# Cross attention with 32 queries by four sets of key blocks on the partitions, and the turn of the probabilities moved to VectorE

**Trace summary.** How to read it: one execution, slowest core, us unless ns; L and a number is a source line. 1 busy time by engine, 2 the same in 40 slices (tenths; PEclk the granted TensorE clock), 3 DMA queues, 4 the chain that set the end, 5 groups by cost and what they waited for, 6 DMA issues and landing times. The chain is left out here.

```text
span 3002.1 us, 56132 instructions
## 1 busy us (share of the span) xinstructions
PE 2788.8 (93%) x24053; PEld 2233.1 (74%) x24056; DVE 1646.2 (55%) x3356; ACT 1200.9 (40%) x1887; POOL 114.8 (4%) x102
## 2 busy tenths in 40 slices
PE   6999898999599999999999999999999978679987
PEld 3444777789478888888888888888888866657864
DVE  4332533657645555554555455555555478874487
ACT  2121222345344434443344344433444231725675
POOL 0000200210200000000000000000000013010000
PEclk9999999999799999999999999999999989789988
DMA  7987111458621101111011101110111010014300
GB/s 255 312 302 249 46 34 37 149 202 269 216 75 48 34 26 37 48 34 37 26 48 41 41 15 48 48 34 18 45 48 37 30 47 15 24 43 162 119 15 28
DMA packets 150406, 250.87 MB, mean 84 GB/s; under 512 B 23296, under 2 KB 79616, under 8 KB 149904
## 3 DMA queue, kind: packets, MB, share of 16 engines
q1 hardware_dynamic: 140944, 222.12, 22.8%
q10 hardware_dynamic: 6656, 16.78, 1.7%
q0 software_dynamic: 2560, 8.39, 0.8%
HBM read 223.14 MB, written 24.12 MB: 82 GB/s over the span
## 5 line engine op out<-in xcount | busy, mean ns | idle before, releaser
L91 PE MATMUL xa_J<-xa_c_hi,xa_wk_hi 128*128 128x402 f32 x1024 | 365.4, 357 | 6.1 <-ACT xa_kT L2237 4.8
L2349 DVE CUSTOM_DVE_ANT_0 xa_pr<-xa_S,xa_m 128x402 f32<-128x402 f32 x512 | 271.1, 572 | 165.9 <-PE xa_S L2498 165.9
L92 PE MATMUL xa_J<-xa_c_lo,xa_wk_hi 128*128 128x402 f32 x1024 | 355.0, 347 | 0.0
L93 PE MATMUL xa_J<-xa_c_hi,xa_wk_lo 128*128 128x402 f32 x1024 | 354.9, 347 | 0.0
L91 PE MATMUL xa_J<-xa_wv_hi,xa_c_hi 128*128 128x512 f32 (+1 forms) x832 | 335.6, 403 | 0.0
L2237 ACT ACTIVATE xa_kT<-xa_J,cl_bk 128x402 f32<-128x402 f32 x256 | 151.7, 593 | 458.9 <-PE xa_J L93 458.9
L92 PE MATMUL xa_J<-xa_wv_lo,xa_c_hi 128*128 128x512 f32 (+1 forms) x832 | 327.6, 394 | 0.0
L93 PE MATMUL xa_J<-xa_wv_hi,xa_c_lo 128*128 128x512 f32 (+1 forms) x832 | 327.5, 394 | 0.0
L2376 DVE TENSOR_TENSOR cl_v<-xa_J,cl_bv 128x512 f32<-128x512 f32 (+1 forms) x208 | 143.5, 690 | 263.3 <-PE xa_J L93 225.6
L2253 ACT ACTIVATE xa_pr<-xa_pr,xa_nm 128x1608 f32<-128x1608 f32 x128 | 208.6, 1632 | 94.9 <-DVE xa_nm L2365 94.9
L91 PEld LDWEIGHTS xa_J<-xa_c_hi,xa_wk_hi 128*128 128x128 f32 x1024 | 193.3, 189 | 68.0 <-ACT xa_kT L2237 44.7
(11 more groups left out here) (513 smaller groups left out, 5388.5 us busy)
## 6 DMA issues: line engine op xcount, KB each, us to landing
bl_rows<-in_ctx SPq DMA_DIRECT2D x40, 1024.0 KB, 9.2
main_x<-in_ctx_cols SPq DMA_DIRECT2D x192, 201.0 KB, 3.0
bl_cols<-in_ctx_cols SPq DMA_DIRECT2D x24, 1024.0 KB, 10.8
moe_raw<-in_L_ffn_routed_w SPq DMA_DIRECT2D x45, 512.0 KB, 4.5
main_qoT<-in_L_ffn_w ACTq DMA_DIRECT2D x32, 512.0 KB, 3.9
main_x<-in_ctx_cols SPq DMA_DIRECT2D x64, 197.5 KB, 2.7
main_qoT<-in_L_attn_W SPq DMA_DIRECT2D x16, 512.0 KB, 3.5
routed_in<-main_qoT SPq DMA_DIRECT2D x1, 7680.0 KB, 22.4
```

Of the source, the lines that this page charges most:

```text
L91: pe.matmul(out, w_hi, x_hi, start=first, stop=False)
L92: pe.matmul(out, w_hi, x_lo, start=False, stop=False)
L93: return pe.matmul(out, w_lo, x_hi, start=False, stop=last)
L2349: nc.vector.tensor_tensor_reduce(out=pr[:, r, ks], in0=S[:, r, 0:KG], in1=m[:, ks], scale=1.0, scalar=NEVER, op0=ALU.add, op1=ALU.max, acc ...
```

**Timings so far.**

| what | value |
|---|---|
| median of 3 runs | 3000.08 us (2997.08 to 3004.58) |
| the profiled execution | 3003.78 us, span 3002.1 us |
| PE busy | 2788.8 us (93%) |
| DVE busy | 1646.2 us (55%) |
| ACT busy | 1200.9 us (40%) |
| 1400 to 1500 us: PE, DVE, ACT busy | 100.00, 52.76, 40.15 us |
| same stretch, granted TensorE clock | 1.00 |
| first and last maximum over keys (L2365) | 886.6 and 2411.7 us |
| context group of 402 keys, issue to landing | 201.0 KB, 3.0 us |
| mask, issue to landing | 100.1 KB, 2.9 us |

**Computes.**

```python
B, S, D, H = (4, 1024, 512, 16)
HD = D // H
q = split_heads(queries @ Wq + bq)
k = split_heads(keys @ Wk + bk)
v = split_heads(values @ Wv + bv)
scores = jnp.einsum('bhqd,bhkd->bhqk', q, k) / jnp.sqrt(jnp.float32(HD))
scores = jnp.where(mask, jnp.float32(-1000000000000000.0), scores)
attn = jax.nn.softmax(scores, axis=-1)
ctx = jnp.einsum('bhqk,bhkd->bhqd', attn, v)
ctx = ctx.transpose(0, 2, 1, 3).reshape(b, sq, d)
return ctx @ Wo + bo
```

**Modification.** A tile of scores now has four sets of key blocks by 32 queries as its rows: set c holds key blocks c, c+4, c+8, ... of 32 keys each, 416 columns. Four heads by 64 queries ("quad" w) make eight such tiles. Because 32 queries stand against blocks of 32 keys, VectorE's transpose of 32 x 32 blocks, in place in SBUF, gives the operand that `result` wants. A query's maximum and sum are now spread over four partitions: the maxima are transposed over TensorE, reduced, and transposed back, and the sums go through a matmul with a matrix of ones where the query is the same. The exponentials (32 for a batch element, 416 keys each, instead of 8 of 1,608) and the multiplication by the inverse (32 of 416) are ScalarE's. The mask is loaded in the new layout, in runs of 32 bytes. The order of the work on all engines is written anew.

```diff
 def load_mask(self, sp, b):
-        for i in range(2):
-            sp.dma_start(self.m8[SEQ * i:SEQ * i + SEQ, :], self.mask[b, 0]).then_inc(self.mask_loaded, 16)
+        whole = KQ - QB
+        for c in range(4):
+            at = slice(QB * c, QB * (c + 1))
+            for h in range(2):
+                runs = self.mask[b, 0, QB * h:QB * (h + 1), 0:4 * whole].rearrange("q (n c k) -> c q n k", c=4, k=QB)[c]
...
# ScalarE
-                def exp(b, u, r):
-                    act.wait_ge(max_ready, HG * (2 * b + u) + r + 1)
-                    nc.scalar.activation(pr[:, r, :], pr[:, r, :], ACT.Exp, bias=nm[:, r:r + 1],
-                                         accum_out=rs[:, r:r + 1]).then_inc(exp_done, 1)
-                def copy_turned(b, g, i):
...
+                def exps(w, i0, i1):
+                    act.wait_ge(nm_ready, w + 1)
+                    for i in range(i0, i1):
+                        now = pieces(w, i // HG, i % HG)
+                        nc.scalar.activation(now, now, ACT.Exp, bias=nm[:, i:i + 1], accum_out=rs[:, i:i + 1]).then_inc(exp_done, 1)
+                def normalise(w):
+                    act.wait_ge(inv_ready, w + 1)
+                    for i in range(2 * HG):
+                        now = pieces(w, i // HG, i % HG)
+                        nc.scalar.activation(now, now, ACT.Copy, scale=ri[:, i:i + 1]).then_inc(scaled, 1)
+                def probabilities(w):
+                    exps(w - 1, 0, 4)
+                    keep_key(w, 2)
+                    exps(w - 1, 4, 6)
+                    keep_key(w, 3)
+                    exps(w - 1, 6, 8)
# VectorE
-                def normalise(b, u, r):
-                def copy_turned(b, g, i):
+                def largest(w):
+                    dve.wait_ge(max_out, w + 1)
+                    nc.vector.tensor_reduce(gmax[:], X.rearrange("i (c q) -> i q c", c=4)[:, None, :, :].to_broadcast([2 * HG, 4, QB, 4]),
+                                            AX.X, ALU.max, negate=True).then_inc(gmax_ready, 1)
+                def keep_largest(w):
+                    dve.wait_ge(max_back, w + 1)
+                    nc.vector.tensor_copy(nm[:], Y).then_inc(nm_ready, 1)
+                def inverse(w):
+                    dve.wait_ge(summed, w + 1)
+                    nc.vector.reciprocal(ri[:], Z).then_inc(inv_ready, 1)
+                def turn(w, i0, i1):
+                    for i in range(i0, i1):
+                        now = pieces(w, i // HG, i % HG)
+                        dve.wait_ge(scaled, 2 * HG * w + i + 1)
+                        nc.vector.transpose(now, now).then_inc(turned, 1)
...
+                    turn(w, 0, 2)
+                    largest(w + 1)
+                    turn(w, 2, 4)
+                    keep_largest(w + 1)
+                    turn(w, 4, 8)
+                    keep_values(b, 4 if last else 5)
+                    inverse(w + 1)
+                    masks(w + 2, 0)
+                    keep_values(b, 5 if last else 6)
+                    masks(w + 2, 1)
# TensorE
-                def turn(b, g):
...
+                def scores(w, h):
+                    pe.wait_ge(k_stored, 4 * w + 4)
+                    for r in range(HG):
+                        hs = slice(HEAD * r, HEAD * (r + 1))
+                        wait_after(pe, masked, 2 * HG * w + HG * (h - 1) + r + 1)
+                        for c in range(4):
+                            last = pe.matmul(S[QB * c:QB * (c + 1), r, 0:KQ].rearrange("p (n k) -> p n k", k=QB), qoT[hs, g, q0:q0 + QB],
+                                             key_blocks[hs, c], start=True, stop=True)
+                        last.then_inc(scored[r], 1)
+                def send_max(w):
+                    pe.wait_ge(masked, 2 * HG * (w + 1))
+                    wait_after(pe, inv_ready, w)
+                    pe.transpose(X, mx[:], ident[:]).then_inc(max_out, 1)
+                def spread_max(w):
+                    pe.wait_ge(gmax_ready, w + 1)
+                    pe.transpose(Y, gmax[:].rearrange("i c q -> i (c q)"), ident[0:2 * HG, 0:2 * HG]).then_inc(max_back, 1)
+                def sums(w):
+                    pe.wait_ge(exp_done, 2 * HG * (w + 1))
+                    pe.matmul(Z, same[:].rearrange("p c i -> p (c i)"), rs[:], start=True, stop=True).then_inc(summed, 1)
...
+                    key_tile(w + 2, 0)
+                    send_max(w + 1)
+                    key_tile(w + 2, 1)
+                    spread_max(w + 1)
+                    key_tile(w + 2, 2)
+                    key_tile(w + 2, 3)
+                    value_tile(b, 4 if last else 5)
+                    sums(w + 1)
+                    scores(w + 2, 0)
+                    value_tile(b, 5 if last else 6)
+                    scores(w + 2, 1)
```

More of the change, by code:

```diff
@@ L2021 @@
 KP = 4 * KG
+QB = SEQ // 2
+KQ = KT * QB
+RUNS = 4
+MASK_DMAS = 11
 VS = KT + 2
@@ L2110, in load_mask @@
     def load_mask(self, sp, b):
-        for i in range(2):
-            sp.dma_start(self.m8[SEQ * i:SEQ * i + SEQ, :], self.mask[b, 0]).then_inc(self.mask_loaded, 16)
+        whole = KQ - QB
[3 more added lines that the diff above has]
+                runs = self.mask[b, 0, QB * h:QB * (h + 1), 0:4 * whole].rearrange("q (n c k) -> c q n k", c=4, k=QB)[c]
+                sp.dma_start(self.m8[at, h, 0:whole].rearrange("q (n k) -> q n k", k=QB), runs).then_inc(self.mask_loaded, 16)
+        for c, w in ((0, QB), (1, QB), (2, 1)):
+            at, j0 = slice(QB * c, QB * (c + 1)), 4 * whole + QB * c
+            rest = self.mask[b, 0, :, j0:j0 + w].rearrange("(h q) j -> q h j", h=2)
+            with self.nc.allow_non_contiguous_dma(reason="the last keys"):
+                sp.dma_start(self.m8[at, :, whole:whole + w], rest).then_inc(self.mask_loaded, 16)
     def load_first(self, sp):
@@ L2125, in group_keys, with cross_attention_stage @@
     return min(KG, KEYS - j * KG)
[L2128 to L2141, removed]
+def cross_attention_stage(nc, loads, qoT, ident, Wo):
     LAST = BATCH - 1
+    QUADS = BATCH * GR
     with ExitStack() as ctx:
@@ L2164, in cross_attention_stage @@
-        CLEARED = 3
+        turned, o_made, o_stored = (s.sem(n) for n in ("turned", "o_made", "o_stored"))
+        CLEARED = 5
         def low_count(b, j, k):
             return KC * (4 * b + j) + k + 1
[L2169 to L2183, removed]
@@ L2185, in bank, with order, place, key_place @@
-        def bank(b, unit):
-            return (len(J_UNITS) * b + J_UNITS.index(unit)) % 2
-        TURNED_IN = (T[:, 0], S[:, 0], S[:, 1], S[:, 2], S[:, 3], T[:, 1], T[:, 0])
+        def order(b):
+            return FIRST_UNITS if b == 0 else LAST_UNITS if b == LAST else J_UNITS
+        def place(b, unit):
+            return len(J_UNITS) * b + order(b).index(unit)
+        def key_place(w, j):
+            return place(w // GR, ("k", w % GR, j))
         def value_slot(b, n):
             return (KT * b + n) % VS
+        def pieces(w, h, r):
+            return pr[:, w % RUNS, h, r, :]
@@ L2256, in copy_turned @@
-                def copy_turned(b, g, i):
[L2257 to L2267, removed]
+                def high_out(k):
+                    act.wait_ge(wo_loaded, 16)
+                    act.wait_ge(k_made, 4 * QUADS)
+                    split_hi(nc, wk_hi[:, k, :], loads.wo_raw[:, k, :]).then_inc(wo_hi_ready, 1)
@@ L2281, in _ @@
-                    if b:
[L2282 to L2297, removed]
@@ L2324, in _ @@
-                for r in range(HG):
-                    exp(LAST, 1, r)
-                for g in (2, 3):
-                    for i in range(0, TG, 2):
-                        copy_turned(LAST, g, i)
-                    keep_result(LAST, g)
+                        highs(b, 3, 0, 2)
+                        keep_result(w - 4)
+                        keep_key(w, 0)
+                        highs(b, 3, 2, 4)
+                        keep_result(w - 3)
+                        keep_key(w, 1)
@@ new lines, in _ @@
+                        probabilities(w)
+                        keep_result(w - 2)
+                        widen_mask(b)
+                        normalise(w - 1)
+                    keep_key(w + 1, 0)
+                    keep_key(w + 1, 1)
+                    probabilities(w + 1)
+                    if b:
+                        keep_result(w - 1)
+                    normalise(w)
+                    keep_key(w + 2, 0)
+                    keep_key(w + 2, 1)
+                    probabilities(w + 2)
@@ new lines, in _ @@
+                    normalise(w + 1)
+                    keep_key(w + 3, 0)
+                    keep_key(w + 3, 1)
+                    if b < LAST:
+                        highs(b + 1, 0)
+                        highs(b + 1, 1)
+                    probabilities(w + 3)
+                    normalise(w + 2)
+                    if b < LAST:
+                        highs(b + 1, 2)
+                for k in range(KC):
+                    high_out(k)
```

(223 more changed lines are left out.)

324 lines of the change are left out of this document (90 added, 234 removed).

**Predicted.** TensorE was taken as the bound: 98.4 - 11.6 + 3 + 5 = 94.8 us an element, 3.6 us less; 16 elements give 58 us, the stage's end some 5 us more, so 2940 us, range 2865 to 3045 us.

**After the run.** Run time went down by 3.6%.

The changed kernel takes 2892.95 us (median of 4 runs, 2888.87 to 2893.63) against 3000.43 us for the kernel before: 107.5 us less, a ratio of 0.9638 with a 95% interval of 0.9622 to 0.9655. The profiled execution has a span of 2891.1 us against 3002.1 us.

What follows compares the result with a forecast made beforehand.

Steps and rivals of the forecast that it cites:

- the turns: TensorE's 26 transposes per four heads, four times a batch element: removing them saves 2.9 us each, 11.6 us an element.
- The price of the exchanges: On TensorE, twelve small exchanges of maxima and sums an element, estimated at 0.25 us each: 3 us added.
- the scores: TensorE's score matmuls in the new layout: claimed to keep their work, with no time added.
- the wait: TensorE waiting for the softmax, from the maximum's return to the matmul of the sums: 1 to 2 us a quad, 5 an element.
- Lengths: Softmax operations: an exponential of 416 keys 0.56 us plus 0.19 for its sum, a block transpose on VectorE 0.85 us.
- Count: TensorE work to fill the softmax wait: only two key tiles and a value tile, about 7.2 us.
- Place in VectorE's queue: The maximum first passes behind block transposes on VectorE, 0.85 us each, before the exponentials can start.
- the ends: End of the stage, where value tiles are kept back to cover the last softmax: some 5 us more saved.
- base of 98.4 us: Time of one batch element in the kernel before, from which the forecast subtracted: about 98.4 us.
- The mask: Mask load in short 32-byte runs: claimed to delay the context load behind it a little, with no size given.
- ScalarE's and VectorE's sums: Total work an element rises to about 60 us on ScalarE and about 70 on VectorE; neither binds.
- The strongest way to the slower side: Exchange of maxima and sums over three engines costs 12 us an element, not 5: about 3050 us; chance of slower 0.27.

**Why the prediction was right in direction and range, and short by 47 us.**

The prediction was 2940 us, with 2865 to 3045 us as its range. Measured were 2892.95 us.

**The main cause of the gain is TensorE's time set free by the turns, as forecast.** The prediction took TensorE to be the bound and priced four turns of 26 transposes at 11.6 us an element. By starts in the trace before, one turn ran from 1406.49 us to the next key tile at 1409.31, 2.82 us, 11.3 us for four. With as many idle transposes put back into the changed kernel it took 3070.77 us (one run), 177.8 us more or 2.78 us for each of 64. So without that relief the change would have cost about 67 us against the kernel before.

**The price of the exchanges was about right.** The prediction had 3 us an element for twelve small matmuls and transposes, an estimate of 0.25 us each with no row behind it. By the starts of the matmuls around them, sending the maxima costs 0.11 us, spreading them 0.35 us (the key tile behind starts 0.42 us after its forerunner instead of 0.18, and its second matmul 0.29 us on instead of 0.18) and the sums 0.1 us to 0.3 us, 0.2 on average: about 0.67 us a quad, 2.7 us an element. The prediction took the scores to stay at their cost; eight tiles of 32 matmuls take 0.91 us to the next start, where eight of 16 took 0.86, 0.4 us more an element.

**The step that failed is the wait: the prediction counted 1 to 2 us a quad, 5 us an element, for the chain from the maximum's return to the matmul of the sums.** The trace of the changed kernel has 0.2 us once an element on that link. TensorE's real wait is another: up to 2.1 us once an element, where the first result stands right behind the last value tile and VectorE must first copy that tile; the prediction had no term for it. With this result placed later the kernel took 2865.65 us, 27.3 us or 1.8 us an element less, and TensorE was busy all of 1400 to 1500 us.

The estimate of the chain was wrong in three ways. The first is priced by runs, the other two by counts and starts in the traces (no run took the results away or put transposes in front of the maximum):

- *Lengths.* An exponential with its sum was taken as 0.56 + 0.19 = 0.75 us and a block transpose as 0.85 us. In the trace they have 0.631 + 0.188 us and 0.576 us, but they follow one another every 0.63 us and about 0.53 us, since each starts before the one ahead has ended. (Nor do the lengths before give 0.56 us: 1632 ns for 1,608 elements and 593 ns for 402 make 0.605 us for 416.) With small operations added until the pace was about 0.75 and 1.02 us, the kernel took 2912.86 us, 18 us more by the ratios, give or take 7. So the lengths account for about 1.2 us an element.
- *Count.* The prediction gave TensorE two key tiles and a value tile, 7.2 us, to fill the chain in every quad (four heads by 64 queries). That holds for two quads of four: 1442.84 us (maximum back) to 1450.27 us (sums) is 7.4 us. In the other two a result of 1.66 us lies between: 1402.17 to 1411.28 us is 9.1 us. In the run just named the sums waited in 30 of 60 quads, the two an element without a result. Two of the four waits of 1 to 2 us fall away by this, an estimated 2.5 us of the 5.
- *Place in VectorE's queue.* The prediction let the maximum pass behind block transposes on VectorE first. In three quads of four it does not: VectorE stood idle for it in 47 of 60, and in one of these the first exponential began at 1443.44 us, 0.6 us after the maximum's return had begun at 1442.84. The eighth sum was read by 1449.54 us, so the chain took 6.7 us, less than TensorE's 7.4. In the fourth quad eight casts of the next context stood in front of the exponentials on ScalarE: the maximum's return began at 1468.32 us, the first exponential at 1469.58, and the last read ended at 1475.64, right before the sums at 1475.76. With the lengths as long as supposed or longer, the two quads without a result waited 0.6 and 0.8 us (8.04 and 8.24 us from return to sums instead of 7.43 and 7.44), 1.4 us instead of 2.5. The difference, an estimated 1.1 us, is left to this step. With 1.2, 2.5 and the 0.2 us that remained, it makes up the 5.

That the time fell inside the range owes something to luck. Had TensorE met no wait at all, 98.4 - 11.6 + 3 = 89.8 us an element and 5 us for the ends would have given about 2857 us, under the range. The wait for the value copy, which the prediction did not have, made up part of the one it had too large, and with it gone the kernel took 2865.65 us, at the lower end of the range.

Summed by measured terms: 97.8 - 11.3 + 2.7 + 0.4 + 1.8 = 91.4 us an element, where the trace has 91.2. Here 1.8 us is the wait for the value copy, by the run with that result later. The prediction's own base of 98.4 us was 0.6 us too long, since it took the groups of maxima to lie half an element apart; that did not touch the difference. Its last term, 5 us for the ends of the stage, came out at 3 us by the medians and 6 us by the two profiled spans.

**The mask and ScalarE's and VectorE's sums were harmless, as forecast.** The prediction said that the mask's 32-byte runs would delay the context a little; no wait of ScalarE or TensorE for a transfer stands in the waits between 900 and 2300 us of the changed kernel, and the context's groups of 402 keys land in 2.6 us (3.0 before). The shorter last group of an element lands in 3.3 us, where it took 2.7; whether the mask causes that is not shown, and nothing waited for it. ScalarE's 61.7 us and VectorE's 59.3 us in 100 leave both idle for over a third. An element is 56 us of ScalarE and 54 us of VectorE, where the prediction had about 60 and about 70, so VectorE's sum was too high by 16 us without touching the time. The strongest way to the slower side was a chain that costs 12 us an element; even with the lengths as long as supposed or longer it cost 1.2 us more.

The Trainium skill, page "ScalarE: Activation LUTs", section "What ACT_TABLE_LOAD costs", gives 280 ns + 0.833 ns an element for an activation with a pointer as bias, and says that back-to-back ones overlap by about 93 ns. By that an estimate for 416 elements is 627 ns; the trace has 631 ns, and the exponential and its read of the accumulator, 0.631 + 0.188 us long, pass in 0.63 us, two overlaps of about 0.1 us. The trace agrees with both.

**What to carry to other kernels.**

On an engine that is busy all the time, price a piece of work by the starts around it: what is removed there comes back, less what is put in its place, and 26 transposes that nobody needed cost just what the removed ones had cost. A chain over other engines that replaces it is free while it fits between the two points where the full engine meets it, so measure that room at each place where it occurs, look at what stands ahead of the chain on each engine, and count with the pace at which its instructions follow one another, not with their lengths. Then look for the one place where the full engine meets a copy of what it has just made: moving one result behind the next tile was worth another 27 us here.

**What the runs showed of the hardware that was not expected.**

- An instruction added to a busy engine, with nothing to wait for, cost less than its length. On ScalarE a copy of 4 elements, 0.19 us long, moved the next exponential by 0.10 us, and one of 32 elements, 0.22 us long, by 0.12 us. On VectorE an addition of 128 elements, 0.25 us long, moved the next transpose by 0.17 us. Where a second addition waited for the first, the two moved it by 0.49 us, so the second cost 0.32 us, more than its length.
- The block transpose in place, 416 elements a partition, took 0.576 us, 1.4 ns an element, where that of another stage took 2.0 ns an element for 1,024 (2058 ns). Both layout and length differ, and no run here separates them. The Trainium skill, page "Vector Engine (DVE) Microarchitecture Reference", section "Measured stream behaviour on trn2", gives 1.0417 ns a column and about 75 ns an instruction after queue overlap for built-in operations with one or two sources, by which an estimate for 416 columns is 508 ns; in the trace the next instruction starts 0.53 us after the in-place transpose, so the trace agrees within 5%, and the 2.0 ns an element of the other one lies well above that rule.
- Scores in 32 matmul records of 32 x 32 tiles took 0.98 us from the first start to the last modelled end, and those in 16 records of 32 x 64 tiles took 0.93 us (416 and 402 columns), though each record is about as long (520 and 522 ns): twice as many of the finer tiles ran side by side in nearly the same time.
- The transpose of the maxima, an output of 8 partitions, delayed the next key tile's first matmul by only 0.03 us and its second by 0.08 us, though its own record is 0.27 us long.
